# Routing of a mixture of experts: half of the tile parts on ScalarE, the top two taken on the exponentials, the own total folded into a matrix

### Which function is being tuned?

```python
x = x + 0.5 * _L1_ffn_ref(...)      # experts, first time
x = x + _L1_attn_ref(...)
x = x + 0.5 * _L1_ffn_ref(...)      # experts, second time

def _L1_ffn_ref(x, router_w, w1, b1, w2, b2):
    B, N, C, F, E, K = (2, 256, 128, 512, 8, 2)
    ...
    logits = jnp.einsum('tc,ec->te', x_flat, router_w)
    probs = jax.nn.softmax(logits, axis=-1)
    top_w, top_idx = jax.lax.top_k(probs, K)
    top_w = top_w / (jnp.sum(top_w, axis=-1, keepdims=True) + 1e-09)
    ...
    sel = jnp.take_along_axis(y, top_idx[:, :, None], axis=1)
    out = jnp.einsum('tkc,tk->tc', sel, top_w)
```

### Which lines change?

ScalarE makes 8 of the 16 tile parts of each group, one instruction per token tile with the tile's factor as an immediate number, and GpSimd makes the other 8; TensorE waits for both. The two best experts are taken on the exponentials themselves; the sum of the exponentials is used only to scale the 1e-9 of the weights' denominator. The matrix that counts earlier tokens holds 0 where it held 1, and -1 where it held 0, so that the count has the tile's own total already taken off, and the subtraction of it goes.

```diff
@@ -1350,6 +1350,7 @@
         in_tile_ready = s.sem("in_tile_ready")
         lane_part_ready = s.sem("lane_part_ready")
         tile_part_ready = s.sem("tile_part_ready")
+        tile_part_too = s.sem("tile_part_too")
         found = s.sb("found", [P, MT])
         none = s.sb("none", [P, MT])
         source_f = s.sb("source_f", [P, MT])
@@ -1375,6 +1376,7 @@
         logits = ps_logit[:, 0:NT * E].rearrange("p (t e) -> p t e", e=E)
 
         GROUP = 16
+        BY_POOL = 8
 
         def spread(col):
             return col[:, :, None].to_broadcast([P, NT, E])
@@ -1397,19 +1399,19 @@
                       allow_small_or_imprecise_dtypes=True).then_inc(made, 1)
             pool.memset(ones_col[:, :], 1.0).then_inc(made, 1)
             pool.memset(everyone[:, :], 1.0).then_inc(made, 1)
-            pool.memset(before[:, :], 1.0).then_inc(before_zero, 1)
+            pool.memset(before[:, :], 0.0).then_inc(before_zero, 1)
 
             pool.wait_ge(before_zero, 1)
-            pool.affine_select(out=before[:, :], in_=before[:, :], compare_op=ALU.is_gt, fill=0.0,
+            pool.affine_select(out=before[:, :], in_=before[:, :], compare_op=ALU.is_gt, fill=-1.0,
                                base=0, pattern=[[1, P]], channel_multiplier=-1).then_inc(made, 1)
 
             pool.wait_ge(made, 9)
             for T in range(0, 2 * NT, GROUP):
-                some = slice(T, T + GROUP)
+                some = slice(T, T + BY_POOL)
 
                 pool.wait_ge(in_tile_ready, T // GROUP + 1)
                 pool.tensor_tensor(tile_part[:, some, :], in_tile[:, some, :],
-                                   choice_tile[:, some, None].to_broadcast([P, GROUP, MT]), ALU.mult)\
+                                   choice_tile[:, some, None].to_broadcast([P, BY_POOL, MT]), ALU.mult)\
                     .then_inc(tile_part_ready, 1)
 
         @block.tensor
@@ -1431,6 +1433,7 @@
                     pe.wait_ge(lists_ready, T // GROUP + 1)
                     pe.wait_ge(lane_part_ready, T // GROUP + 1)
                     pe.wait_ge(tile_part_ready, T // GROUP + 1)
+                    pe.wait_ge(tile_part_too, T // GROUP + 1)
                 pe.matmul(ps_list[:, 0:MT], in_lane[:, T, :], tile_part[:, T, :], start=(T == 0), stop=False)
                 last = pe.matmul(ps_list[:, 0:MT], in_lane[:, T, :], lane_part[:, T, :], start=False,
                                  stop=(T == 2 * NT - 1))
@@ -1440,12 +1443,15 @@
         def _(act):
 
             act.wait_ge(shifted, 1)
-            act.activation(score[:, :, :], prob[:, :, :], ACT.Exp).then_inc(exp_ready, 1)
+            act.activation(prob[:, :, :], prob[:, :, :], ACT.Exp).then_inc(exp_ready, 1)
             for T in range(0, 2 * NT, GROUP):
 
                 act.wait_ge(in_tile_ready, T // GROUP + 1)
                 act.activation(lane_part[:, T:T + GROUP, :], in_tile[:, T:T + GROUP, :], ACT.Copy,
                                scale=choice_lane[:, :]).then_inc(lane_part_ready, 1)
+                for k in range(T + BY_POOL, T + GROUP):
+                    last = act.activation(tile_part[:, k, :], in_tile[:, k, :], ACT.Copy, scale=float(P * k))
+                last.then_inc(tile_part_too, 1)
 
         @block.vector
         def _(dve):
@@ -1463,9 +1469,8 @@
             dve.tensor_tensor(prob[:, :, :], logits, spread(top), ALU.subtract).then_inc(shifted, 1)
 
             dve.wait_ge(exp_ready, 1)
-            then(dve.tensor_reduce(denom[:, :], score[:, :, :], AX.X, ALU.add))
-            then(dve.reciprocal(denom[:, :], denom[:, :]))
-            then(dve.tensor_tensor(prob[:, :, :], score[:, :, :], spread(denom), ALU.mult))
+            dve.tensor_reduce(denom[:, :], prob[:, :, :], AX.X, ALU.add).then_inc(chain, 1)
+            done[0] += 1
             for chosen, p in ((first, p1), (second, p2)):
 
                 then(dve.tensor_reduce(p[:, :], prob[:, :, :], AX.X, ALU.max))
@@ -1481,8 +1486,9 @@
             then(dve.tensor_tensor(both[:, :, :], first[:, :, :], second[:, :, :], ALU.add))
             dve.tensor_copy(both16[:, :], both[:, :, :].rearrange("p t e -> p (t e)")).then_inc(choice_ready, 1)
 
-            then(dve.tensor_tensor(denom[:, :], p1[:, :], p2[:, :], ALU.add))
-            then(dve.tensor_scalar(denom[:, :], denom[:, :], 1e-9, None, ALU.add))
+            then(dve.scalar_tensor_tensor(out=denom[:, :], in0=denom[:, :], scalar=1e-9, in1=p1[:, :],
+                                          op0=ALU.mult, op1=ALU.add))
+            then(dve.tensor_tensor(denom[:, :], denom[:, :], p2[:, :], ALU.add))
             then(dve.reciprocal(denom[:, :], denom[:, :]))
             then(dve.tensor_scalar(denom[:, :], denom[:, :], 0.5, None, ALU.mult))
             dve.tensor_tensor(g.weight[:, 0, :], p1[:, :], denom[:, :], ALU.mult).then_inc(rows_ready, 1)
@@ -1503,7 +1509,6 @@
             then(dve.tensor_tensor_scan(tiles_until[:, :], ones_col[:, 0:E], tiles[:, :], 0.0, ALU.mult, ALU.add))
             then(dve.tensor_tensor(base[:, :], tiles_until[:, :], tiles[:, :], ALU.subtract))
 
-            then(dve.tensor_tensor(until[:, :, :], until[:, :, :], total[:, :, :], ALU.subtract))
             then(dve.tensor_tensor(until[:, :, :], until[:, :, :],
                                    ps_before[:, 0:NT * E].rearrange("p (t e) -> p t e", e=E), ALU.add))
             then(dve.scalar_tensor_tensor(out=place[:, :, :], in0=base[:, None, :].to_broadcast([P, NT, E]),
```

### What did one profiled run look like?

The page is one execution under the profiler, slowest core; times in us unless marked ns, Lnnn a source line. Parts: engine busy times, 40 slices in busy tenths (PEclk is TensorE's granted clock), DMA queues, the critical chain, the costliest instruction groups (busy, mean ns, idle before and its releaser), DMA issues. The chain is left out here.

```text
span 2063.0 us, 38947 instructions
## 1 busy us (share of the span) xinstructions
PE 1709.4 (83%) x11082; PEld 1404.7 (68%) x11083; DVE 1325.4 (64%) x2900; ACT 1017.7 (49%) x2217; POOL 860.1 (42%) x929
## 2 busy tenths in 40 slices
PE   6788989989887538886299999999999999549883
PEld 4456656656645337775288899889889988538772
DVE  3589888888888373332656776677677677573334
ACT  5878778777675215553233433333344334225551
POOL 0686877877886237775100100010010000057772
PEclk9879889889767658999689999999999999659997
DMA  2334434434444221112200000000000000101115
GB/s 78 118 118 136 148 112 140 141 116 138 144 129 136 79 85 45 48 49 54 61 1 0 0 0 0 0 0 0 0 0 0 0 0 0 41 14 50 49 48 137
DMA packets 90064, 124.53 MB, mean 60 GB/s; under 512 B 12314, under 2 KB 45534, under 8 KB 89472
## 3 DMA queue, kind: packets, MB, share of 16 engines
q1 hardware_dynamic: 79904, 104.23, 16.1%
q0 software_dynamic: 9216, 17.85, 3.0%
q10 hardware_dynamic: 864, 1.51, 0.2%
HBM read 108.34 MB, written 16.25 MB: 60 GB/s over the span
## 5 line engine op out<-in xcount | busy, mean ns | idle before, releaser
L2004 ACT ACTIVATE attn_probs<-attn_ps_s,attn_neg_max 128x128 f32<-128x128 f32 (+7 forms) x258 | 190.6, 739 | 369.4 <-DVE attn_neg_max L2042 283.8
L511 POOL TENSOR_TENSOR taps_in<-mac_state,mac_c_all 128x512 f32<-128x512 f32 x256 | 325.9, 1275 | 71.7 <-DVE mac_state L941 61.3
L1927 PE MATMUL attn_ps_o<-attn_v,attn_pT 128*128 x2304 | 303.4, 277 | 3.7 <-issue 3.2
L1927 PEld LDWEIGHTS attn_ps_o<-attn_v,attn_pT 128*128 128x128 f32 x2304 | 277.5, 192 | 9.2 <-issue 7.2
L1901 PE MATMUL attn_ps_s<-attn_xk,attn_y 128*128 (+1 forms) x1158 | 267.7, 358 | 1.1 <-ACT attn_probs L2004 1.1
L2042 DVE TENSOR_REDUCE attn_neg_max<-attn_ps_s 128x1 f32<-128x128 f32 (+7 forms) x258 | 194.0, 752 | 74.4 <-PE attn_ps_s L1903 74.1
L1851 POOL CAST attn_m<-attn_m_all 128x256 fp32r (+1 forms) x33 | 13.1, 400 | 546.1 <-PE attn_ps_p L1871 545.8
L1672 ACT ACTIVATE experts_hT<-experts_ps_h,experts_b 128x128 f32<-128x128 f32 x576 | 164.2, 368 | 104.2 <-PE experts_ps_h L1639 104.2
L1901 PEld LDWEIGHTS attn_ps_s<-attn_xk,attn_y 128*128 128x128 f32 x1158 | 195.3, 190 | 26.4 <-issue 1.3
L1150 PE MATMUL mac_bank<-ident,taps_in 128*128 128x128 f32 x1024 | 190.5, 325 | 14.9 <-POOL taps_in L511 14.9
L2079 DVE COPY attn_pT<-attn_ps_t 128x512 f32<-128x512 f32 (+3 forms) x384 | 198.5, 545 | 2.7
(11 more groups left out here) (255 smaller groups left out, 3058.7 us busy)
## 6 DMA issues: line engine op xcount, KB each, us to landing
mac_c_all<-c_rows SPq DMA_DIRECT2D x256, 256.0 KB, 3.2
mac_b_all<-c_rows SPq DMA_DIRECT2D x48, 256.0 KB, 3.6
combine_rows<-expert_rows SPq DMA_DIRECT2D x32, 256.0 KB, 4.9
w<-in_w SPq DMA_DIRECT2D x2, 2048.0 KB, 9.9
experts_xs<-token_rows,source POOLq DMA_INDIRECT x144, 2.5
expert_rows<-experts_ys,target POOLq DMA_INDIRECT x144, 2.3
x<-in_hidden SPq DMA_DIRECT2D x8, 256.0 KB, 5.8
token_rows<-mac_stage SPq DMA_DIRECT2D x8, 256.0 KB, 3.7
```

The lines of the kernel that those rows point to most:

```text
L511: pool.tensor_tensor(read[:, i % READS, :], state[:, i % STATES, :], c_all[:, i % CSLOTS, :], ALU.mult)\
L1927: last = pe.matmul(ps_o[:, 0:D], pT[:, s % 2, j * P:(j + 1) * P], v[:, G % 2, j, (s // TB) * D:(s // TB + 1) * D], start=(j == 0), stop=(j ...
L2004: act.activation(probs[:, s % 2, 0:n], ps_s[:, s % 2, 0:n], ACT.Exp, bias=neg_max[:, s % 2:s % 2 + 1], accum_out=row_sum[:, s % 4:s % 4 + ...
```

### How fast was the old version?

| | |
|---|---|
| time, median of 3 runs | 2069.03 us (2064.78 to 2072.6) |
| profiled execution, its own time | 2064.77 us |
| its span | 2063.0 us |
| TensorE busy | 1709.4 us (83%) |
| VectorE busy | 1325.4 us (64%) |
| ScalarE busy | 1017.7 us (49%) |
| GpSimd busy | 860.1 us (42%) |
| `tile_part` on GpSimd (L1411), x8, shortest/median/longest | 4014/4093/4095 ns |
| first `tile_part` of each routing starts at | 750.5 and 1814.9 us |

### Faster or slower?

Run time went down by 0.68%.

The changed kernel takes 2054.2 us (median of 6 runs, 2053.03 to 2055.69) where the kernel before takes 2068.54 us (6 runs beside them): 14.3 us less, a ratio of 0.9932 with a 95% interval of 0.9921 to 0.9942. That interval is 12.0 to 16.3 us. The profiled execution took 2055.69 us, the longest of its six; the one of before, at 2064.77 us, was the shortest of all its runs. So the two traces differ by less than the medians: 9.4 us of span.

The account below looks back on a forecast made before the run. Two routing stages were taken as bound by VectorE's waited chain, then VectorE and GpSimd taking turns. Chain 1.35 and lists 3.8 us gave 5.1 per stage, 10.3 in two, from 2069 to 2058.7; forecast 2058.5 us, range 2053 to 2064.

Parts of the forecast that it names:

- The chain: VectorE's waited operations in each routing stage: removed ones and the unwaited sum save about 1.35 us per stage.
- The three steps that were named: In each routing chain the reciprocal, the product with it and the own total's subtraction go: 0.35, 0.42, 0.42 us busy.
- Taking turns: In the lists, GpSimd's own work halves from 1.97 to about 1.0 us; periods fall from 5.4 to 4.4, 3.8 us per stage.
- The rival, that the 4 us are GpSimd's own: In the lists, halving leaves in_tile unblocked, period about 3.6 us, whole gain near 15 us; no separate chance given.
- ScalarE has room: In each group of the lists, ScalarE's 1.25 us lane part and eight copies of 2.3 us fit the new period: 3.5 us.
- The forecast's way to a slower kernel: In the lists, ScalarE's copies cost 0.6 us each, 6.1 us per group, giving 2074 us; slower had chance 0.02.
- The sum: Over both routing stages: 5.1 us each, 10.3 us in two, from 2069 to 2058.7 us; forecast 2058.5 us.
- over 0.5%: Whole kernel: faster by over 0.5% had chance 0.52, within 0.5% 0.46, slower 0.02.
- the assumption under the sum: The change acts only in the two routing stages, each about 42 us, where nothing else of the kernel runs.

Follow-up runs that it names:

- filled form: Chain and matrix changes alone, plus three tiny VectorE copies per routing behind the owner list; 2064.62 us beside 2067.61 us for the kernel before, ratio 0.9987.
- unfilled form: Kernel before with only VectorE's chain and count-matrix changes, GpSimd making all tile parts; 2059.93 us beside 2067.61 us on the same chip, ratio 0.9965.

### Why was the prediction right, and what it left out?

**The main cause.** The change is faster because the two routing stages, in which nothing else runs, are 5.20 us shorter each, 10.4 us of the 14.3 us measured. With the tile parts split between ScalarE and GpSimd and nothing else changed, a stage lost 3.77 us and the kernel took 2061.32 us beside 2068.26; with VectorE's shorter chain and the folded matrix alone, a stage lost 1.44 us; the two sum to 5.21.

**The chain: forecast 1.35 us per stage, measured 1.44.** Pricing each removed operation of a waited chain at its time from start to start was right. The three steps that were named add up to 1.31 us (0.39, 0.46 and 0.46), a little under the 1.35 given. What the forecast left out is the sum of the exponentials: its successor no longer waits and starts 0.34 us after it, where 0.45 is the step of a waited operation of this size. With the own total folded into the matrix and nothing else changed, a stage lost 0.47 us.

**Taking turns: forecast 3.8 us per stage, measured 3.77.** The profile shows GpSimd's product of 128x1152 as 4.01 us busy. The forecast read that as 2 us of waiting for in_lane, the VectorE instruction that builds the lane matches, and 2 us of work, because its end lay a work's length behind in_lane's end and in_tile, VectorE's next instruction, ended 1.22 us after it. With half the size the product showed 3.05 us, 0.96 less, and with VectorE made to wait it took 1.15 us, a little over the 1.0 forecast. in_lane took 2.28 to 2.29 us with GpSimd beside it and 2.29 us without, so this is waiting in turn and not two engines that slow each other. The rival, that the 4 us are GpSimd's own and half of them would free in_tile altogether, is refuted by the same numbers: in_tile was still held, at 2.30 us where it takes 1.35 free, and a period of the lists fell to 4.43 us, not to 3.6. The 14.3 us measured lie near the 15 us that the forecast gave this rival, but that is chance: its own terms (three periods shorter by 1.8 us, a last product that ends 2.0 us sooner, and 1.35 us of the chain) give about 17.5 us in two stages, and the surplus measured stands outside the routing. The Trainium skill, "SBUF — State Buffer", section "Who interferes with whom", says that a VectorE instruction with two SBUF inputs contends with a GpSimd instruction that reads SBUF, calls the ports that the two engines share an exclusive lock, and says that the order of issue decides which one blocks. By that rule, the trace agrees: in_lane and in_tile have two inputs in SBUF, GpSimd's product, started 0.24 us after in_lane, ended 1.00 us after in_lane's end, and the next in_tile took 0.95 us longer than alone (2.30 for 1.35).

**ScalarE has room: held.** Its lane part and eight small copies took 2.47 us (1809.58 to 1812.05), where up to 3.5 us were allowed, and it then waited 1.95 us for the next in_tile. The forecast's way to a slower kernel, ScalarE's small copies at 0.6 us each, is far off: eight of them took 1.31 us together.

**The sum: forecast 10.3 us, 2058.5 us; measured 14.3 us, 2054.2 us.** (10.3 us under 2069 are 2058.7; the forecast gave 2058.5.) The time lies inside the range of 2053 to 2064 us, near its lower end, and the gain of 0.7% is on the side of "over 0.5%", which had a chance of 0.52. The sum missed 4 us of 14.3, so that the time falls inside the range owes something to the width of the range. What failed is the assumption under the sum that the change acts only in the routing stages. Taking three instructions per stage out of VectorE's program also changed the attention, which the change does not touch. It is one loop of 16 rounds, and TensorE waited 1.7 us less over its 15 turns; in one such turn, compared in two traces, VectorE was ready 0.12 us sooner. In the five traces of kernels with the shorter VectorE program, 15 rounds take 673.1 to 673.3 us, in the six others 674.7 to 675.2 us. With three tiny copies per stage put back, which make a stage 0.1 us longer, the kernel with the shorter chain and the folded matrix alone became 4.7 us slower (2064.62 us against 2059.93 on one chip), and the longer wait was there again. A rival, that the surplus was a matter of one chip or comparison, fell with this pair, and with a second timing of the changed kernel, 13.4 us under the kernel before.

The 10.4 us of the stages and the 1.6 us of the attention's loop make 12.0 us; the interval of the result begins at 12.0. The remaining 2 us, and 3 of the 4.7 us of the filled form, are not located. Single traces of one kernel differ by as much: of the 4.8 us between the traces of the filled and the unfilled form, 1.7 stand ahead of the first routing's first maximum, where the two programs are the same. A small part may lie behind the attention: from its first store to the next first maximum all six traces with the longer program take 24.0 us, and three of the five others 23.1 to 23.2 us.

Why the turn takes longer at one place of the program than at another was not settled either. What goes with it is a transfer of instructions: in the six traces with the longer turns one of 8 KB comes about 1 us after the loop's first round, in the five others not there, but about 1 us after the last. The Trainium skill, "Runtime: NRT & Kernel Launch", section "Instruction fetch mechanics", says that a taken branch whose target lies outside the window of pages held needs a fetch before execution goes on. Such a fetch is not what these turns wait for: from 1140 to 1750 us, where 13 rounds end, no trace has a transfer of instructions, and the longer turn is there all the same. That the length of the turn goes with where the loop lies is all that these traces show.

### What carries over to other kernels?

When GpSimd and VectorE work side by side on products of two tiles, read their busy times as work plus waiting: look whether one ends a constant time after the other's end, and price a smaller operation by its work alone. In a stage where one chain is all that runs, the sum of start-to-start times came out to a tenth of a microsecond here. Below half a per cent, look twice at a gain: here six tiny copies on VectorE, worth 0.2 us by the stages, moved the kernel by 4.7 us. A version of the kernel filled up to the old number of instructions tells such a shift from the change's own gain.

### What was not expected of the hardware?

- Three instructions fewer per stage on VectorE, ahead of the attention loop, took 0.11 us from each of 15 loop turns (5.4 us of waiting for 7.1); one fewer per stage took nothing from them (7.1 us).
- In the second expert phase the kernels with three instructions fewer show a shorter wait of VectorE for "issue", 40.1 to 41.6 us instead of 46.0 to 46.7, yet the phase gains next to nothing (from the source list to the last combine 220.4 us in the changed kernel, 220.9 before).
- Small activations of 128x72 are recorded at 246 ns each, but eight of them in a row take 1.31 us: each starts about 0.15 us behind the one before.
- Two executions of the kernel before differed by 2.4 us in the attention, practically all of it ahead of the end of the loop's first round, with a mean granted clock of 0.73 and 0.61 in a stretch of 30 us there.
